# Two operations in place of three for the layer norms of an early-fusion embedding kernel

## The chip, the cores and the metric

The kernel runs on one core of one Trainium2 chip. The metric is the device time of one execution in microseconds (us); each figure for a kernel is the median of several executions. A core has five engines, each with its own in-order queue of instructions: TensorE (PE, matrix products; its weight loads are shown as PEld), VectorE (DVE), ScalarE (ACT), GpSimd (POOL), and SyncE (SP), which here only issues DMA transfers. They wait for one another through semaphores.

## The reference

Eight batches of 256 image tokens and 128 text tokens, 256 wide, pass through four stages. Only the first two matter here.

- Token stage: an attention-free mixing of the image tokens, `y = sigmoid(q) * (ew @ (ek * v)) / (ew @ ek)`, then `h = y @ out_w + out_b + x` and a layer norm: `(h - mu) * rsqrt(var + 1e-5) * ln_g + ln_b`.
- Text stage: an embedding and four transformer layers. Each layer has attention with 16 heads of width 16, `h = layernorm(h + attention) * g1 + be1`, then `layernorm(h + relu(h @ w1 + b1) @ w2 + b2) * g2 + be2`.
- After that a causal pooled attention over all 384 tokens of a batch, and a mixture of eight experts with two chosen per token and a fixed capacity.

All values are float32.

## The kernel before

The program is a row of blocks, one per stage, and each engine's queue is written out by hand: the order of the calls in a block is the order in which that engine runs them. A block ends when all its engines have ended.

**Token stage** (`tok_phase`). A loop over the eight batches t, each in two row tiles of 128 tokens (tt = 0, 1). TensorE projects a batch (L315), mixes it over the tokens (L323), transposes the gated result (L330) and projects it out (L337). VectorE's order in iteration t is `gate(t, 0)`, `weigh(t + 1, 0)`, `gate(t, 1)`, `weigh(t + 1, 1)`, `norm(t - 1, 0)`, `residual(t, 0)`, `norm(t - 1, 1)`, `residual(t, 1)`. `gate` (L510 to L512) makes the sigmoid's quotient, `weigh` (L504) multiplies the keys' exponentials, which ScalarE makes, with the values. `residual` adds the input (L517), takes mean and variance with `bn_stats` and `bn_aggr` (L519, L521) and, behind the second row tile, adds epsilon for both (L523). POOL raises this to the power -0.5 (L305). `norm`, one batch later, subtracts the mean and multiplies by the root (L531), multiplies by gamma (L532) and adds beta (L533).

**Text stage** (`txt_phase`). Eight steps t, two for each layer, since a step takes four of the eight batches (j = 0 to 3). A step has eight slots of attention; slot sl needs the row maxima of its scores. `row_max(t, sl)` on VectorE takes them (L1101, L1104, L1105), TensorE transposes them in `shift_columns` (L755), ScalarE copies the result, and TensorE recomputes the scores by key with the shift (L745, L750; L724 are the scores by query). ScalarE takes the exponentials, TensorE multiplies them with the values (L793), VectorE transposes the heads' outputs in `heads_out` (L1109 to L1114), TensorE projects them (L801). Between the slots TensorE runs the feed-forward part of the step before, u = t - 1 (L822 up, L833 down), and at the end the next step's projections.

Each batch has two layer norms, one after the attention (`residual1`, `norm1`) and one after the feed-forward part (`residual2`, `norm2`). Both residuals add (L1131, L1146) and call `stats` (L1117 to L1120); POOL makes the root (L644 for the first norm, L656 for the second); `norm` (L1123 to L1125) finishes. VectorE's order in a step is: `row_max(t, 3)`, `heads_out(t, 0)`, `residual2(u, 0)`; `row_max(t, 4)`, `residual1(t, 0)`, `residual2(u, 1)`, `norm1(t, 0)`; `row_max(t, 5)`, `heads_out(t, 1)`, `norm2(u, 0)`, `residual2(u, 2)`; `row_max(t, 6)`, `residual1(t, 1)`, `norm2(u, 1)`, `residual2(u, 3)`, `norm1(t, 1)`; `row_max(t, 7)`, `norm2(u, 2)`, `norm2(u, 3)`, `heads_out(t, 2)`, `residual1(t, 2)`, `heads_out(t, 3)`, `norm1(t, 2)`; then the copies of the next step's keys with `residual1(t, 3)` and `norm1(t, 3)` between them. In the first step, which has no step before it, preparations of bias rows for the third stage stand in their place. Behind the last step come `residual2` and `norm2` of step 7, mixed with the statistics of the third stage; its last entries are `norm2(7, 2)` and `norm2(7, 3)`.

An instruction in a `Chain` increments a semaphore, and VectorE waits for it before it goes on (`ch.link`). That orders a write and the read that follows it. Instructions without a link may follow one another more closely.

Of the kernel before, what the change touches and what calls it, by code (L numbers as in the profile page):

```python
# [12 lines left out]
ALU = mybir.AluOpType  # L13
# [9 lines left out]
TPB = (L_TOK + L_TXT) // P  # L23
# [10 lines left out]
START = 64  # L34
# [143 lines left out]
def Hst(Hs, tile, c=None):  # L178

    x = Hs[:, bass.ds(tile, 1), :].rearrange("p o d -> p (o d)")  # L180
    return x if c is None else x[:, c * P:(c + 1) * P]
# [46 lines left out]
def tok_phase(s, made):  # L228
    sem = s["sem"]
    if made is None:  # L230
        names = ["tw_load", "tb_load", "tm_load", "tw_mask", "tw_exp", "tw_tr", "tw_ready", "x_loaded0", "x_loaded1", "proj_done", "tokact_done", "ekv_done",
                 "mix_done", "y_done", "yt_tr", "yt_done", "o_done", "tvar_done", "trstd_done", "tok_out",
                 "tok_chain", "waited", "tz_scaled"]
        return {n: sem(n) for n in names}
    g = made
    nc, a, K, ident, Hs, ps, sb = s["nc"], s["a"], s["K"], s["ident"], s["Hs"], s["ps"], s["sb"]
# [6 lines left out]
    gb = sb("tok_gb", [P, 2, D])  # L243
# [7 lines left out]
    Z = sb("tok_z", [P, 2, 2, D])  # L251
# [13 lines left out]
    with blk:  # L265
# [230 lines left out]
        def _(dve):  # L496
# [17 lines left out]
            def residual(t, tt):  # L514
                u = t % 2
                dve.wait_ge(g["o_done"], START + 2 * t + tt + 1)
                nc.vector.tensor_tensor(out=Z[:, u, tt, :], in0=ps[:, 7, 0:D], in1=XR[:, u, tt, :], op=ALU.add).then_inc(g["tz_scaled"], 1)  # L517
                dve.wait_ge(g["tz_scaled"], START + 2 * t + tt + 1)
                ch.link(nc.vector.bn_stats(ST[:, u, tt, :], Z[:, u, tt, :]))  # L519
                dve.sem_inc(g["waited"], 1)  # L520
                ch.link(nc.vector.bn_aggr(MV[:, u, tt, :], ST[:, u, tt, :]))  # L521
                if tt == 1:
                    nc.vector.tensor_scalar(out=VE[:, u, :], in0=MV[:, u, :, 1], scalar1=EPS, scalar2=None, op0=ALU.add).then_inc(g["tvar_done"], 1)  # L523

            def norm(t, tt):
                u = t % 2
                if t < 0:
                    return
                dve.wait_ge(g["trstd_done"], START + t + 1)
                z = Z[:, u, tt, :]  # L530
                ch.link(nc.vector.tensor_scalar(out=z, in0=z, scalar1=MV[:, u, tt, 0:1], scalar2=RS[:, u, tt:tt + 1], op0=ALU.subtract, op1=ALU.mult))  # L531
                ch.link(nc.vector.tensor_tensor(out=z, in0=z, in1=gb[:, 0, :], op=ALU.mult))  # L532
                nc.vector.tensor_tensor(out=Hst(Hs, t * TPB + tt), in0=z, in1=gb[:, 1, :], op=ALU.add).then_inc(g["tok_out"], 1)  # L533

            dve.wait_ge(g["tm_load"], START + 32)
            nc.vector.tensor_tensor(out=wb[:], in0=wb[:], in1=msk[:].bitcast(U8), op=ALU.mult).then_inc(g["tw_mask"], 1)
# [36 lines left out]
def txt_phase(s, made):  # L573
    sem = s["sem"]
    if made is None:
        names = ["ids_loaded", "ids_chain", "ids_ready", "sw_emb", "emb_ready", "w_loaded0", "w_loaded1", "aids_ready", "ones_set",
                 "h_tr", "ht_done", "qk_mm", "q_done", "q2_done", "k_done", "k2_done", "v_mm", "v_done", "s_mm", "shift_done", "shift_tr", "shiftT_done", "strips_mm",
                 "st_mm", "exp_done", "pv_mm", "heads_read", "heads_done", "wc_mm", "z1_done", "var1_done", "rstd1_done", "h1_done", "h1b_done",
                 "h1_tr", "h1t_done", "ff1_mm", "ff1_done", "ff2_mm", "z2_done", "var2_done", "rstd2_done", "txt_out",
                 "txt_chain", "txt_waited"]  # L580
        return {n: sem(n) for n in names}
    g = made
    nc, a, K, ident, Hs, ps, sb = s["nc"], s["a"], s["K"], s["ident"], s["Hs"], s["ps"], s["sb"]
# [37 lines left out]
    def tile_of(t, j):  # L621
        return (t % 2) * (G * TPB) + j * TPB + 2

    def w_of(t):
        return W[(t // 2) % 2]
# [7 lines left out]
    with blk:  # L633
# [450 lines left out]
        def _(dve):  # L1084
# [31 lines left out]
            def stats(z, i, j, t, count):  # L1116
                ch.link(nc.vector.bn_stats(ST[:, i, j, :], z))  # L1117
                dve.sem_inc(g["txt_waited"], 1)
                ch.link(nc.vector.bn_aggr(MV[:, i, j, :], ST[:, i, j, :]))
                nc.vector.tensor_scalar(out=VE[:, i, j:j + 1], in0=MV[:, i, j, 1:2], scalar1=EPS, scalar2=None, op0=ALU.add).then_inc(g[count], 1)  # L1120

            def norm(z, i, j, ga, be, to, count):
                ch.link(nc.vector.tensor_scalar(out=z, in0=z, scalar1=MV[:, i, j, 0:1], scalar2=RS[:, i, j:j + 1], op0=ALU.subtract, op1=ALU.mult))  # L1123
                ch.link(nc.vector.tensor_tensor(out=z, in0=z, in1=ga, op=ALU.mult))
                nc.vector.tensor_tensor(out=to, in0=z, in1=be, op=ALU.add).then_inc(g[count], 1)  # L1125

            def residual1(t, j):
                dve.wait_ge(g["wc_mm"], START + G * t + j + 1)
# [5 lines left out]

            def norm1(t, j):
                dve.wait_ge(g["rstd1_done"], START + G * t + j + 1)
                norm(Z[:, j, :], 0, j, w_of(t)["vec"][:, 1, :], w_of(t)["vec"][:, 2, :], Z[:, j, :], "h1_done")

            def residual2(t, j):
                if t < 0:  # L1140
# [9 lines left out]
            def norm2(t, j):  # L1150
                if t < 0:
                    return
                dve.wait_ge(g["rstd2_done"], START + G * t + j + 1)
                norm(H1B[:, t % 2, j, :], 1, j, w_of(t)["vec"][:, 3, :], w_of(t)["vec"][:, 4, :], Hst(Hs, tile_of(t, j)), "txt_out")

            def scale_attn_weights():
                dve.wait_ge(mg["aw_load"], START + 16 * 13)
# [1016 lines left out]
```

## Time and profile before

| | |
|---|---|
| time, median of 3 runs | 1421.44 us (1421.1 to 1422.78) |
| the profiled execution: time, span of its trace | 1420.84 us, 1418.8 us |
| granted TensorE clock, mean over the span | 0.936 of full speed (2.4 GHz) |
| busy in the span: PE, DVE, ACT, POOL | 1230.9, 759.5, 514.3, 254.1 us |
| token stage, text stage | to 138 us, 138 to 720 us |

The span runs from the first instruction to the last. A busy time is that of an engine in the whole span; what an engine waits for in one stage is read from that stage's rows.
### The profile page before, as it was taken

Reading aid. Unit: us, or ns where it says so; the run is one execution under the profiler, and the core shown is the slowest. Engines: PE = TensorE matmul, PEld = TensorE weight load, DVE = VectorE, ACT = ScalarE, POOL = GpSimd, SP = SyncE. Lnnn points to the kernel's source line nnn. Section 1 sums busy time; section 2 is a strip of 40 time slices with the busy share of each in tenths; the row PEclk is TensorE's granted clock in tenths of the full one; section 3 lists DMA queues with packets and bytes.
Section 4 is the critical chain, followed back from the end, with each engine's and each line's share of the span. In section 5 each row is a group of like instructions: output and inputs, shape, how many; then the busy total and the mean of one; then the engine's idle time right before and its main releaser. Section 6 shows DMA issues by size and latency. Waiting matters only on the chain. (4 is left out here: it accounts for less than half of the span.)

```text
span 1418.8 us, 19470 instructions
## 1 busy us (share of the span) xinstructions
PE 1230.9 (87%) x7230; PEld 860.3 (61%) x7230; DVE 759.5 (54%) x1928; ACT 514.3 (36%) x1135; POOL 254.1 (18%) x256
## 2 busy tenths in 40 slices
PE   5888789998989898989889988976389999999990
PEld 3555445555556464646635544544279999999990
DVE  2787654747565656566524455554246455554620
ACT  1123234343343433343324434422245445363520
POOL 2200010101010111111110022223203233232331
PEclk9899679999999999999989999996599999999996
DMA  3154000003000300000061001101333444435224
GB/s 79 35 153 133 1 1 1 1 1 108 1 1 1 109 1 1 1 1 1 1 259 42 12 35 34 45 34 57 88 91 69 107 79 98 106 72 138 26 25 106
DMA packets 57725, 76.41 MB, mean 54 GB/s; under 512 B 11360, under 2 KB 51552, under 8 KB 57056
## 3 DMA queue, kind: packets, MB, share of 16 engines
q1 hardware_dynamic: 44080, 57.94, 13.8%
q0 software_dynamic: 11904, 15.31, 6.4%
q10 hardware_dynamic: 1648, 1.90, 0.5%
q8 instruction: 59, 0.97, 0.3%
q14 instruction: 34, 0.28, 0.1%
HBM read 49.62 MB, written 28.66 MB: 55 GB/s over the span
## 5 line engine op out<-in xcount | busy, mean ns | idle before, releaser
L1975 POOL DMA_INDIRECT mixed_rows<-shared,token_of x64 | 105.8, 1653 | 290.0 <-DMA mixed_rows<-shared,token_of 194.6
L1101 DVE TENSOR_REDUCE neg_max<-banks 128x8 f32<-128x1024 f32 x64 | 78.2, 1222 | 129.2 <-PE banks L724 126.5
L2015 PE MATMUL banks<-w_proj_hi,gelu_hi 128*120 128x256 f32 x512 | 144.2, 282 | 1.4 <-DVE shared L2069 1.4
L2015 PE MATMUL banks<-w_proj_hi,gelu_lo 128*120 128x256 f32 x512 | 143.2, 280 | 0.0
L2015 PE MATMUL banks<-w_proj_lo,gelu_hi 128*120 128x256 f32 x512 | 142.8, 279 | 0.0
L2050 ACT ACTIVATE hidden<-banks 128x480 f32<-128x480 f32 x128 | 71.5, 559 | 167.2 <-issue 159.1
L2103 DVE TENSOR_TENSOR gelu_lo<-hidden,gelu_hi 128x480 fp32r<-128x480 f32 x128 | 84.4, 659 | 88.4 <-ACT gelu_hi L2052 88.4
L996 ACT ACTIVATE probsT<-banks 128x512 f32<-128x512 f32 x128 | 69.5, 595 | 159.2 <-PE banks L750 159.2
L822 PE MATMUL banks<-h1T,w 128*128 128x512 f32 x224 | 103.9, 606 | 3.9 <-ACT h1T L1000 3.4
L833 PE MATMUL banks<-w,ff1T 128*128 128x256 f32 x448 | 106.2, 385 | 0.0
L2000 PE MATMUL banks<-x_expertT_hi,w_fc_hi 128*128 128x480 f32 x256 | 98.6, 385 | 5.4 <-issue 5.4
L745 PE MATMUL banks<-qT_masked,kT 32*128 32x256 f32 x512 | 95.6, 451 | 5.1 <-ACT shiftT L989 5.1
L1464 PE MATMUL banks<-shared,a_gT 128*128 128x512 f32 x192 | 99.5, 642 | 0.0
L2000 PE MATMUL banks<-x_expertT_hi,w_fc_lo 128*128 128x480 f32 x256 | 99.0, 387 | 0.0
L2000 PE MATMUL banks<-x_expertT_lo,w_fc_hi 128*128 128x480 f32 x256 | 98.5, 385 | 0.0
L2015 PEld LDWEIGHTS banks<-w_proj_hi,gelu_hi 128*120 128x120 f32 x512 | 92.9, 181 | 1.6 <-DVE shared L2069 1.6
L2015 PEld LDWEIGHTS banks<-w_proj_hi,gelu_lo 128*120 128x120 f32 x512 | 93.0, 182 | 0.0
L2015 PEld LDWEIGHTS banks<-w_proj_lo,gelu_hi 128*120 128x120 f32 x512 | 92.9, 182 | 0.0
L724 PE MATMUL banks<-kT_masked,qT 32*128 32x256 f32 x504 | 92.2, 443 | 0.5
L833 PEld LDWEIGHTS banks<-w,ff1T 128*128 128x128 f32 x448 | 81.8, 190 | 15.8 <-issue 4.4
L2069 DVE TENSOR_SCALAR shared<-banks,weight_of 120x256 f32<-120x256 f32 x64 | 30.9, 484 | 90.1 <-PE banks L2015 90.1
L2052 ACT ACTIVATE gelu_hi<-hidden 128x480 fp32r<-128x480 f32 x128 | 77.5, 605 | 4.1
(264 smaller groups left out, 2299.0 us busy)
## 6 DMA issues: line engine op xcount, KB each, us to landing
w<-in_L_txt_W SPq DMA_DIRECT2D x8, 1024.0 KB, 8.3
w_raw<-in_L_ffn_c_fc SPq DMA_DIRECT2D x8, 1024.0 KB, 6.7
w_raw<-in_L_ffn_c_proj SPq DMA_DIRECT2D x8, 1024.0 KB, 8.1
dispatched<-zero_rows SPq DMA_DIRECT2D x4, 1950.0 KB, 18.0
shared<-dispatched SPq DMA_DIRECT2D x16, 487.5 KB, 4.8
mixed_rows<-hidden SPq DMA_DIRECT2D x24, 128.0 KB, 1.8
tok_x<-in_x SPq DMA_DIRECT2D x8, 256.0 KB, 3.5
out<-mixed_rows SPq DMA_DIRECT2D x2, 768.0 KB, 7.5
```

Source lines behind the costliest of these rows:

```text
L724: return nc.tensor.matmul(ps[:, BA + i % 2, (i // 2) * 256:(i // 2 + 1) * 256], QT[r:r + 32, c, j * P:(j + 1) * P], K2[r:r + 32, c, j, :, ...
L745: nc.tensor.matmul(ps[:, BB + i % 2, (i // 2) * 256:(i // 2 + 1) * 256], KT[r:r + 32, c, j * P:(j + 1) * P], Q2[r:r + 32, c, j, :, :].rear ...
L822: last = nc.tensor.matmul(ps[:, BD[m % 2], :], w_of(t)["w1"][:, c, m * P:(m + 1) * P], h1T[:, c, :], start=(c == 0), stop=(c == DC - 1))
L833: last = nc.tensor.matmul(ps[:, BD[j % 2], 0:D], F1T[:, m, j * P:(j + 1) * P], w_of(t)["w2"][:, m, :], start=(m == 0), stop=(m == MC - 1))
L1101: ch.link(nc.vector.tensor_reduce(out=NM[:], in_=ps[:, BA:BA + 2, :].rearrange("p b (i l) -> p (b i) l", i=4), op=ALU.max, axis=AX.X, nega ...
L1464: last = nc.tensor.matmul(ps[:, bank, :], GT[:, j, c, :], W[:, c, 2 * i:2 * i + 2, :].rearrange("p i n -> p (i n)"), start=False, stop=(c ...
L1975: pool.indirect_dma_start(out=s["acc"], out_offset=bass.IndirectOffsetOnAxis(ap=TI[:, n % RING, t:t + 1], axis=0), in_=YO[:, n % 2, t, :], ...
L2000: last = nc.tensor.matmul(ps[:, FCB[m % 4], 0:HALF], FC[e % 2][x][:, c, m * P:(m + 1) * P], XT[y][:, h, c, :], start=((c, x, y) == (0, 0, ...
L2015: last = nc.tensor.matmul(ps[0:CT, 5 + t % 2, 0:D], GH[x][:, h, m, t * CT:(t + 1) * CT], PJ[e % 2][y][:, m, :], start=((m, x, y) == (0, 0, ...
L2050: nc.scalar.activation(G4[:, m % 4, :], ps[:, FCB[m % 4], 0:HALF], ACT.Gelu).then_inc(g["gelu_done"], 1)
L2052: nc.scalar.activation(GH[0][:, h, m, :], G4[:, m % 4, :], ACT.Copy).then_inc(g["g_hi"], 1)
L2103: nc.vector.tensor_tensor(out=GH[1][:, n % 2, m, :], in0=G4[:, m % 4, :], in1=GH[0][:, n % 2, m, :].bitcast(F32), op=ALU.subtract).then_in ...
```

## The change

The three operations of a norm become two. The first, `(z - mean) * gamma`, needs no root and is issued in the residual, right behind the variance. The second, `(...) * root + beta`, stays where `norm` stands. Both are `scalar_tensor_tensor`. The two links inside a norm go; a new semaphore orders the first operation and the second (`tcentered` in the token stage, `c1_done` and `c2_done` in the text stage), which adds a wait ahead of the second. The third stage's norms are not touched.

```diff
 # tok_phase, VectorE
                 if tt == 1:
                     nc.vector.tensor_scalar(out=VE[:, u, :], in0=MV[:, u, :, 1], scalar1=EPS, scalar2=None, op0=ALU.add).then_inc(g["tvar_done"], 1)
+                nc.vector.scalar_tensor_tensor(out=Z[:, u, tt, :], in0=Z[:, u, tt, :], scalar=MV[:, u, tt, 0:1], in1=gb[:, 0, :], op0=ALU.subtract, op1=ALU.mult).then_inc(g["tcentered"], 1)
...
                 dve.wait_ge(g["trstd_done"], START + t + 1)
-                z = Z[:, u, tt, :]
-                ch.link(nc.vector.tensor_scalar(out=z, in0=z, scalar1=MV[:, u, tt, 0:1], scalar2=RS[:, u, tt:tt + 1], op0=ALU.subtract, op1=ALU.mult))
-                ch.link(nc.vector.tensor_tensor(out=z, in0=z, in1=gb[:, 0, :], op=ALU.mult))
-                nc.vector.tensor_tensor(out=Hst(Hs, t * TPB + tt), in0=z, in1=gb[:, 1, :], op=ALU.add).then_inc(g["tok_out"], 1)
+                dve.wait_ge(g["tcentered"], START + 2 * t + tt + 1)
+                nc.vector.scalar_tensor_tensor(out=Hst(Hs, t * TPB + tt), in0=Z[:, u, tt, :], scalar=RS[:, u, tt:tt + 1], in1=gb[:, 1, :], op0=ALU.mult, op1=ALU.add).then_inc(g["tok_out"], 1)
...
 # txt_phase, VectorE: at the end of stats, and norm
+                ga = w_of(t)["vec"][:, 1 + 2 * i, :]
+                nc.vector.scalar_tensor_tensor(out=z, in0=z, scalar=MV[:, i, j, 0:1], in1=ga, op0=ALU.subtract, op1=ALU.mult).then_inc(g[("c1_done", "c2_done")[i]], 1)
...
-                ch.link(nc.vector.tensor_scalar(out=z, in0=z, scalar1=MV[:, i, j, 0:1], scalar2=RS[:, i, j:j + 1], op0=ALU.subtract, op1=ALU.mult))
-                ch.link(nc.vector.tensor_tensor(out=z, in0=z, in1=ga, op=ALU.mult))
-                nc.vector.tensor_tensor(out=to, in0=z, in1=be, op=ALU.add).then_inc(g[count], 1)
+            def norm(z, i, j, t, to, count):
+                dve.wait_ge(g[("c1_done", "c2_done")[i]], START + G * t + j + 1)
+                be = w_of(t)["vec"][:, 2 + 2 * i, :]
+                nc.vector.scalar_tensor_tensor(out=to, in0=z, scalar=RS[:, i, j:j + 1], in1=be, op0=ALU.mult, op1=ALU.add).then_inc(g[count], 1)
```

## Rows read from the trace of the kernel before

**Rows 1.** Busy time by stretch: span, each engine's busy us (instructions), clock, DMA.

```profile
205.00:660.00 455.00, 430.95 (x2996) 252.11 (x2996) 270.42 (x657) 174.43 (x381) 48.06 (x77) 0.99 0.06 18
```

**Rows 2.** Waits of TensorE, 140 to 720 us: total us, times, longest.

```profile
PE banks L755 <- DVE shift_parts L1105: 29.0, 19, 5.1
PE banks L793 <- DVE heads_raw L1109: 6.5, 6, 1.3
PE banks L807 <- DVE z L1125: 1.4, 1, 1.4
```

**Rows 3.** Timeline of TensorE, step 4: start, duration, instruction [idle before].

```profile
454.74 0.23 PE L755 MATMUL banks<-ident_bf,shift_parts 128*128 128x128 bf16 x1 [0.30 <-DVE shift_parts L1105]
467.91 0.23 PE L755 MATMUL banks<-ident_bf,shift_parts 128*128 128x128 bf16 x1 [1.64 <-DVE shift_parts L1105]
471.01 0.64 PE L793 MATMUL banks<-probsT,v_ones 128*32 128x128 f32 x16 [1.04 <-DVE heads_raw L1109]
```

**Rows 4.** Groups of VectorE by line: count, busy us, mean ns, idle before.

```profile
L1124 DVE TENSOR_TENSOR z<-z,w_vec 128x256 f32<-128x256 f32 x32 | 13.6, 426 | 1.1
L1123 DVE TENSOR_SCALAR z<-z,txt_mv,txt_rs 128x256 f32<-128x256 f32 x32 | 12.8, 399 | 2.5 <-POOL txt_rs L644 2.1
L1748 DVE SCALAR_TENSOR_TENSOR a_weighted_k<-a_e,a_recip,a_mixed 128x256 f32<-128x256 f32 x24 | 11.6, 484 | 0.9
```

**Rows 5.** Timeline of VectorE: norm1 of step 4 and its successor; third stage.

```profile
451.80 0.41 DVE L1123 TENSOR_SCALAR z<-z,txt_mv,txt_rs 128x256 f32<-128x256 f32 x1
453.04 1.22 DVE L1101 TENSOR_REDUCE neg_max<-banks 128x8 f32<-128x1024 f32 x1
...
789.13 0.48 DVE L1748 SCALAR_TENSOR_TENSOR a_weighted_k<-a_e,a_recip,a_mixed 128x256 f32<-128x256 f32 x1
789.54 0.15 DVE L1747 RECIPROCAL a_recip<-a_sum 128x1 f32<-128x1 f32 x1
```

**Rows 6.** Timeline, token stage: a middle batch; ahead of the last batch's gate.

```profile
99.67 0.42 DVE L504 TENSOR_TENSOR tok_ek<-banks,tok_ek 128x256 f32<-128x256 f32 x1 [0.62 <-ACT tok_xr L440]
122.03 0.17 DVE L523 TENSOR_SCALAR tok_ve<-tok_mv 128x2 f32<-128x2 f32 x1
124.83 0.44 PE L330 MATMUL banks<-consts,tok_y 128*128 128x128 f32 x2 [0.64 <-DVE tok_y L512]
```

**Rows 7.** Timeline, first text step: norm1(0, 0) and the shift of slot 5.

```profile
167.55 0.41 DVE L1123 TENSOR_SCALAR z<-z,txt_mv,txt_rs 128x256 f32<-128x256 f32 x1 [0.74 <-POOL txt_rs L644]
173.27 0.29 PE L755 MATMUL banks<-ident_bf,shift_parts 128*128 128x128 bf16 x1 [4.89 <-DVE shift_parts L1105]
```

**Rows 8.** Timeline of VectorE, step 4, around slots 4 and 7.

```profile
445.74 1.22 DVE L1101 TENSOR_REDUCE neg_max<-banks 128x8 f32<-128x1024 f32 x1 [0.55 <-PE banks L724]
463.65 0.42 DVE L1146 TENSOR_TENSOR h_b<-banks,h_b 128x256 f32<-128x256 f32 x1 [0.51 <-PE banks L833]
466.21 1.22 DVE L1101 TENSOR_REDUCE neg_max<-banks 128x8 f32<-128x1024 f32 x1
470.25 0.71 DVE L1109 STREAM_TRANSPOSE heads_raw<-banks 128x512 f32<-128x512 f32 x1
```

**Rows 9.** Timeline, end of the text stage.

```profile
717.83 0.66 POOL L656 TENSOR_TENSOR txt_rs<-txt_ve,consts 128x1 f32<-128x1 f32 x1 [2.90 <-DVE txt_ve L1120]
719.81 0.42 DVE L1125 TENSOR_TENSOR hidden<-h_b,w_vec 128x256 f32<-128x256 f32 x1
720.81 1.09 PE L1452 MATMUL banks<-consts,a_u 128*128 128x128 f32 x4 [4.50 <-PEq L633]
```

**Rows 10.** Busy time by stretch, behind slot 7 of three steps.

```profile
261.00:266.00 5.00, 4.74 (x35) 2.96 (x35) 4.27 (x11) 1.28 (x4) 0.00 (x0) 0.66 0.00 0
537.00:542.00 5.00, 3.96 (x37) 2.54 (x37) 3.71 (x9) 2.03 (x6) 0.00 (x0) 0.91 0.02 3
542.00:547.00 5.00, 5.00 (x33) 3.79 (x32) 1.81 (x6) 1.54 (x5) 0.55 (x1) 0.75 0.00 0
681.00:686.00 5.00, 5.00 (x19) 3.95 (x16) 0.28 (x1) 2.03 (x4) 0.00 (x0) 0.65 0.00 0
```

More of the change, by code:

```diff
@@ L232, in tok_phase @@
                  "mix_done", "y_done", "yt_tr", "yt_done", "o_done", "tvar_done", "trstd_done", "tok_out",
-                 "tok_chain", "waited", "tz_scaled"]
+                 "tok_chain", "waited", "tz_scaled", "tcentered"]
         return {n: sem(n) for n in names}
@@ L579, in txt_phase @@
                  "h1_tr", "h1t_done", "ff1_mm", "ff1_done", "ff2_mm", "z2_done", "var2_done", "rstd2_done", "txt_out",
-                 "txt_chain", "txt_waited"]
+                 "c1_done", "c2_done", "txt_chain", "txt_waited"]
         return {n: sem(n) for n in names}
@@ L1120, in stats @@
                 nc.vector.tensor_scalar(out=VE[:, i, j:j + 1], in0=MV[:, i, j, 1:2], scalar1=EPS, scalar2=None, op0=ALU.add).then_inc(g[count], 1)
-            def norm(z, i, j, ga, be, to, count):
-                ch.link(nc.vector.tensor_scalar(out=z, in0=z, scalar1=MV[:, i, j, 0:1], scalar2=RS[:, i, j:j + 1], op0=ALU.subtract, op1=ALU.mult))
-                ch.link(nc.vector.tensor_tensor(out=z, in0=z, in1=ga, op=ALU.mult))
-                nc.vector.tensor_tensor(out=to, in0=z, in1=be, op=ALU.add).then_inc(g[count], 1)
+                ga = w_of(t)["vec"][:, 1 + 2 * i, :]
[4 more added lines that the diff above has]
+                nc.vector.scalar_tensor_tensor(out=to, in0=z, scalar=RS[:, i, j:j + 1], in1=be, op0=ALU.mult, op1=ALU.add).then_inc(g[count], 1)
             def residual1(t, j):
@@ L1136, in norm1 @@
                 dve.wait_ge(g["rstd1_done"], START + G * t + j + 1)
-                norm(Z[:, j, :], 0, j, w_of(t)["vec"][:, 1, :], w_of(t)["vec"][:, 2, :], Z[:, j, :], "h1_done")
+                norm(Z[:, j, :], 0, j, t, Z[:, j, :], "h1_done")
             def residual2(t, j):
@@ L1153, in norm2 @@
                 dve.wait_ge(g["rstd2_done"], START + G * t + j + 1)
-                norm(H1B[:, t % 2, j, :], 1, j, w_of(t)["vec"][:, 3, :], w_of(t)["vec"][:, 4, :], Hst(Hs, tile_of(t, j)), "txt_out")
+                norm(H1B[:, t % 2, j, :], 1, j, t, Hst(Hs, tile_of(t, j)), "txt_out")
             def scale_attn_weights():
```

## The prediction

> **What bounds the kernel now.** I read the busy shares by stretch first. Between 205 and 660 us, the middle of the text stage, TensorE (PE) is busy for 431 of 455 us at a granted clock of 0.99, VectorE (DVE) for 270 [rows 1]. So TensorE bounds this stage, and a change on VectorE is worth only what it takes out of TensorE's idle time. Next the waits: the reader sees that over the whole text stage TensorE's longest waits are for VectorE, 29.0 us in 19 waits for the row shifts (L755), 6.5 us in six for the head transposes (L793), 1.4 us in one for a normalised row (L807) [rows 2]. Then the timeline of one step: three waits, 0.30, 1.64 and 1.04 us [rows 3]. The first two stand in each of the steps t = 1 to 7, the third in steps 2 to 6 and, 1.3 us long, in step 7. All three stand behind normalisations on VectorE's in-order queue: norm1(t, 0) ahead of row_max(t, 5); norm1(t, 1) ahead of row_max(t, 7); norm2(u, 2) and norm2(u, 3) ahead of heads_out(t, 2).
>
> **The price of one normalisation.** Today's three operations take 399 + 426 + 426 ns (the beta addition like the gamma multiply) [rows 4]. From the start of the first to the start of the next unchained instruction it is 453.04 - 451.80 = 1.24 us [rows 5]. The new form, two operations on two tiles and a scalar per partition, is on VectorE already, at the same size and with both tiles in SBUF: 484 ns [rows 4]; its unchained successor starts 0.41 us after it [rows 5]. In place it does not occur before. From below, it cannot be under the multiply of two tiles without a scalar, 426, or 0.36 from start to start; from above, it does the work of two of today's, 399 + 426 = 0.83. I take 0.41, since the nearest row differs only in where its output goes. A pair in sequence then costs 0.82, 0.42 less than today; a norm whose first half was done earlier costs 0.41, 0.83 less. (At 0.36 the sum below would be 1.7 us larger; the upper end is rival 4.)
>
> The two chained links that go with each norm are a part of that: the follower of an unchained operation starts 0.07 us before its end [rows 5]. The Trainium skill (VectorE: DVE Perf Modes, "The DRAIN you can't avoid") says in effect that a semaphore after each operation costs nothing, since the next one waits for the pipe either way. By that the pair would cost 0.97 against 1.25, a gain of 0.28, and the sum below would be 13.4 in place of 15.5; the overlap in the trace speaks for the larger one.
>
> **Part by part.**
> Token stage. norm is shorter, but what follows it, residual, waits for TensorE. The new first operation of row tile tt = 1 stands behind the variance and ahead of the next batch's gate, so the gate starts 0.41 later. In a middle batch the instruction after the gate, the weighing L504, is idle for 0.62 us until ScalarE has its input [rows 6]: this hides 0.41 there (without that cover it would be 0.4 for each of six batches). Before the last batch nothing hides it: its gate follows directly on the variance at 122.03, and TensorE waits 0.64 for its product [rows 6]. Cost 0.4. The tail itself, norm(7, 0) and norm(7, 1), is worth nothing: VectorE then still stands idle for the text scores. POOL's reciprocal root waits only for the variance, which is issued ahead of the new operation; no DMA is added or moved.
>
> First text step (t = 0). norm1 starts when POOL has the root, after 0.74 us of idle time [rows 7]. The new first half lies in that idle time, so norm1 shrinks from 1.24 to 0.41. Behind it stand the bias preparations and then row_max(0, 5), for which TensorE waits 4.89 [rows 7]; the same again ahead of row_max(0, 7), with the longest wait of all, 5.1 [rows 2]. Two gains of 0.83: 1.7.
>
> Steps 1 to 7. At row_max(t, 5) the chain is residual2(u, 1), its new first half, norm1(t, 0): 0.42 less. The wait is 0.30 [rows 3], to which comes the 0.1 to 0.2 by which L755 otherwise overlaps the matmul ahead of it; I take 0.42 (0.30 would make the sum 0.8 smaller). At row_max(t, 7) residual2(u, 3) starts on TensorE's word, after 0.51 of idle time [rows 8], so it moves forward with TensorE, and the pair behind it is again 0.42 shorter; of 1.64 us some 1.2 stays. Twice 0.42 in seven steps: 5.9. At L793, norm2(u, 2) and norm2(u, 3) stand between row_max(t, 7) at 466.21 and the transpose at 470.25 [rows 8]; both now have their first half done before row_max, so the transpose comes 1.66 earlier, more than the wait. All of the six waits goes: 6.5 [rows 2]. Next is then TensorE itself.
>
> What the added halves delay: row_max(t, 4), behind residual2(u, 0), has 0.55 of idle time [rows 8] for 0.41; row_max(t, 6) has a shortened norm2 ahead of it; heads_out(t, 3) and the copy of the plain keys come 0.41 later, but TensorE comes to them only behind projections of the next step. Uncovered, each would cost up to 0.4 a step.
>
> End of the text stage. norm1(7, 2) now needs 0.48 to its end against 1.24 and the 0.07 of overlap, out of the 1.4 us wait [rows 2]: 0.8. Last, norm2(7, 2) and norm2(7, 3): today the second ends at 719.81 + 0.42 = 720.23, and the next stage's first matmul, after 4.50 us of idle time, starts at 720.81 [rows 9]. Now the first half of tile 3 and norm2(7, 2) fit into the time of POOL's root, which ends at 717.83 + 0.66 = 718.49 [rows 9]; then some 0.1 of signalling and 0.48: 719.1. Gain 1.1, and every later stage moves with it.
>
> Sum of these: 0.4 - 1.7 - 5.9 - 6.5 - 0.8 - 1.1 = -15.6, 15.5 unrounded.
>
> **The clock.** After the waits ahead of slot 7 TensorE's clock fell in three of seven steps: 0.66 over 261 to 266; 0.91 and 0.75 over 537 to 547; 0.65 over 681 to 686 [rows 10]. Time lost there is 5 us times (1 - clock): 1.7, then 0.45 + 1.25 = 1.7, and 1.75. Each time TensorE had just stood idle for the 1.64 us or more, and in the latter two then for the 1.04 or 1.3. Of this idle time less than half stays. I take it that the first two drops go (-3.4) and the last, in the step that has no projections to fill it, stays. The Trainium skill (TensorE: Matmul & The Clock Gate, "HAM oscillation") names idle gaps as the cause of such a fall; these rows agree.
>
> The profiled execution took 1420.84 us (span 1418.8 and 2.0 around it); minus 15.5 and 3.4 is 1401.9. The median of the runs, 1421.44, is 0.6 higher: 1402.5.
>
> **Rivals.**
> 1. No clock drop goes: 1421.4 - 15.5 = 1405.9. For it: equal waits bring a drop in some steps and not in others, so more than the wait decides. Against: every drop here follows such a wait.
> 2. All three go: another 1.75 [rows 10], 1400.7 or a little less.
> 3. Drops in all seven steps, since a shorter step moves where its waits fall. Four more at 1.7 than today: 1405.9 + 6.8 = 1412.7. For it: 1.2 us of idle time stays at L755. Against: the second wait, which followed closely, is gone.
> 4. The new form is dearer in place; say it takes s from start to start. A step then changes by 2 x (2s - 1.24) at the two row_max and gains 2 x (1.24 - s), at most 1.04, at L793. At s = 0.83 both are 0.82 to 0.84, and what is left is small: nothing gained (1420 to 1422). From there on it is slower. At s = 1.0: 1.52 - 0.48 = 1.04 in seven steps, 7.3; in the token stage 0.38 beyond the cover in six batches and 1.0 in the last, 3.3; less some 1.2 in the first step and at the end: 9.4, or 1430.8. For it: no row has it in place. Against: today's multiply writes in place and takes 426 [rows 4].
>
> **Chances.** Forecast 0.42, first rival 0.25, second 0.11, third 0.12, the fourth 0.05 for nothing gained and 0.04 for slower; 0.01 is left for a greater gain. The range reaches from below the second rival to the third: 1396 to 1412. A measurement of this kernel tells about 0.2% (2.8 us) from no change: faster 0.91, within it 0.05, slower 0.04.
>
> **What would show it.** In the profile after: the new operation at about 484 ns, 160 times; the 0.30 before L755 gone and the 1.64 near 1.2; no wait of L793 for the head transpose; the waits in the first step at 4.1 and 4.3; the idle time of L504 near 0.2; the next stage 1.1 us sooner behind the last down-projection; a clock of 1.00 behind slot 7. It is wrong if the new operation takes over 0.6 us, or if in place of VectorE an equally long wait for ScalarE stands before the shift matmuls.

## The result, and the profile after

The changed kernel takes 1400.26 us (median of 4 runs, 1399.8 to 1403.46), the kernel before beside it 1422.11 (4 runs, 1421.1 to 1425.64): a ratio of 0.9851, 95% interval [0.9837, 0.9865]. The forecast was 1402.5. The profiled execution took 1400.52 us against 1420.84, a gain of 20.3 where 18.9 was forecast for it; its span is 1398.6 us and its mean clock 0.935.

Line numbers after: the shift transpose L755 is L754, the head product L793 is L792, the h1 transposes L807 are L806; the new first operation is L1121 (L524 in the token stage), the second L1126 (L532). First the busy row of the page, then the groups of VectorE by line (count, busy us, mean ns, idle before).

```profile
PE 1229.4 (88%) x7230; PEld 859.8 (61%) x7230; DVE 730.1 (52%) x1848; ACT 514.3 (37%) x1135; POOL 263.5 (19%) x256
```

```profile
L1121 DVE SCALAR_TENSOR_TENSOR h_b<-h_b,txt_mv,w_vec 128x256 f32<-128x256 f32 x32 | 15.2, 476 | 0.1
L1126 DVE SCALAR_TENSOR_TENSOR z<-z,txt_rs,w_vec 128x256 f32<-128x256 f32 x32 | 15.0, 468 | 1.3 <-POOL txt_rs L643 1.3
L524 DVE SCALAR_TENSOR_TENSOR tok_z<-tok_z,tok_mv,tok_gb 128x256 f32<-128x256 f32 x16 | 8.2, 511 | 0.3
L532 DVE SCALAR_TENSOR_TENSOR hidden<-tok_z,tok_rs,tok_gb 128x256 f32<-128x256 f32 x16 | 7.6, 477 | 0.6 <-POOL tok_rs L305 0.6
```

PE's busy time hardly moves (1230.9 to 1229.4), VectorE's falls by 29.4 us; the time fell because VectorE's share of it stood in front of TensorE. The new form costs 468 to 511 ns here, near the 484 of the row that the forecast took [rows 4]. What counts is the distance between starts. VectorE's timeline in step t = 4 (start, duration, instruction), around row_max(4, 4) and row_max(4, 7):

```profile
445.26 0.47 DVE L1121 SCALAR_TENSOR_TENSOR h_b<-h_b,txt_mv,w_vec 128x256 f32<-128x256 f32 x1
445.66 0.47 DVE L1126 SCALAR_TENSOR_TENSOR z<-z,txt_rs,w_vec 128x256 f32<-128x256 f32 x1
446.06 1.21 DVE L1100 TENSOR_REDUCE neg_max<-banks 128x8 f32<-128x1024 f32 x1
...
458.38 0.48 DVE L1126 SCALAR_TENSOR_TENSOR z<-z,txt_rs,w_vec 128x256 f32<-128x256 f32 x1
458.77 1.22 DVE L1100 TENSOR_REDUCE neg_max<-banks 128x8 f32<-128x1024 f32 x1
...
460.32 0.88 DVE L1126 SCALAR_TENSOR_TENSOR hidden<-h_b,txt_rs,w_vec 128x256 f32<-128x256 f32 x2
461.11 0.71 DVE L1108 STREAM_TRANSPOSE heads_raw<-banks 128x512 f32<-128x512 f32 x1
```

Each new operation takes 0.40 from start to start (445.26, 445.66, 446.06) where 0.41 was forecast, and a pair 0.79 to 0.80 against 1.24 [rows 5]. The two norm2 (460.32, two instructions in one row) take 0.79 together ahead of the heads' transpose.

TensorE's waits in the text stage (total us, times, longest), then its timeline at slot 7 of step 4, idle time in brackets:

```profile
PE banks L754 <- DVE shift_parts L1104: 18.8, 13, 2.6
PE banks L744 <- ACT shiftT L988: 5.1, 8, 0.7
...
PE banks L806 <- DVE z L1126: 0.5, 1, 0.5
```

```profile
460.47 0.23 PE L754 MATMUL banks<-ident_bf,shift_parts 128*128 128x128 bf16 x1 [1.19 <-DVE shift_parts L1104]
...
462.46 0.64 PE L792 MATMUL banks<-probsT,v_ones 128*32 128x128 f32 x16
```

Against [rows 2, 3]: L754 falls from 29.0 us in 19 waits to 18.8 in 13, no wait for VectorE is left ahead of L792, and the h1 wait falls from 1.4 to 0.5. Of the three waits of a step the 0.30 and the 1.04 are gone and 1.64 is 1.19. At most 0.2 of what is left at slot 7 is the norms': TensorE's last score product ends at 458.58 and row_max starts at 458.77; the rest is row_max itself.

The token stage (TensorE ahead of batch 1's product, VectorE's L504 in a middle batch, TensorE ahead of the last batch's product), the first text step (norm1(0, 0), then the shifts of slots 5 and 7) and the end:

```profile
51.22 0.44 PE L330 MATMUL banks<-consts,tok_y 128*128 128x128 f32 x2 [2.21 <-DVE tok_y L512]
99.59 0.42 DVE L504 TENSOR_TENSOR tok_ek<-banks,tok_ek 128x256 f32<-128x256 f32 x1 [0.23 <-ACT tok_xr L440]
125.15 0.44 PE L330 MATMUL banks<-consts,tok_y 128*128 128x128 f32 x2 [1.03 <-DVE tok_y L512]
169.20 0.48 DVE L1126 SCALAR_TENSOR_TENSOR z<-z,txt_rs,w_vec 128x256 f32<-128x256 f32 x1 [0.45 <-POOL txt_rs L643]
174.08 0.29 PE L754 MATMUL banks<-ident_bf,shift_parts 128*128 128x128 bf16 x1 [2.13 <-DVE shift_parts L1104]
188.92 0.23 PE L754 MATMUL banks<-ident_bf,shift_parts 128*128 128x128 bf16 x1 [2.62 <-DVE shift_parts L1104]
699.16 0.73 POOL L655 TENSOR_TENSOR txt_rs<-txt_ve,consts 128x1 f32<-128x1 f32 x1 [2.72 <-DVE txt_ve L1119]
699.39 1.02 DVE L1126 SCALAR_TENSOR_TENSOR hidden<-h_b,txt_rs,w_vec 128x256 f32<-128x256 f32 x2
700.99 0.84 PE L1453 MATMUL banks<-consts,a_u 128*128 128x128 f32 x4 [3.34 <-PEq L632]
```

Busy time by stretch, after (columns as in [rows 1]): behind slot 7 of steps 1, 5 and 7. Before, the clock of these stretches was 0.66, 0.75 to 0.91 and 0.65 [rows 10].

```profile
260.00:265.00 5.00, 4.64 (x42) 3.27 (x43) 2.80 (x8) 2.77 (x8) 0.00 (x0) 1.00 0.01 2
527.00:532.00 5.00, 4.83 (x43) 3.44 (x44) 2.64 (x7) 2.78 (x9) 0.00 (x0) 1.00 0.02 3
663.00:668.00 5.00, 5.00 (x19) 3.84 (x20) 0.14 (x1) 2.03 (x4) 0.00 (x0) 0.66 0.00 0
```

The gain, cut at TensorE's landmarks (first shift of a step, first matmul of the third stage), beside the forecast's terms:

| stretch | before | after | change | forecast |
|---|---|---|---|---|
| to the first shift of step 0 | 140.41 | 140.72 | +0.3 | +0.4 |
| step 0 | 74.25 | 73.96 | -0.3 | -1.7 |
| step 1 to the last shift of step 7 | 461.11 | 445.89 | -15.2 | -14.5 |
| from there to the h1 transposes of norm1(7, 2) | 15.49 | 12.27 | -3.2 | -2.1 |
| from there to the third stage | 29.55 | 28.15 | -1.4 | -1.1 |
| the rest of the span | 698.0 | 697.6 | -0.4 | 0 |

(The forecast's 14.5 is 5.9 at the two row_max, 5 x 1.04 = 5.2 at L793, 3.4 of clock; the sixth wait of L793, 1.3, and norm1(7, 2), 0.8, fall into the next stretch.)

### The profile page after: what moved, and what is told of

Read it like the earlier page. It is cut to its first block and busy times, and to the rows that moved or that the text cites. A ratio compares the mean times of both kernels' runs of the same rounds, so it can differ in the third digit from the quotient of the medians.

```text
span 1398.6 us, 19465 instructions
## 1 busy us (share of the span) xinstructions
PE 1229.4 (88%) x7230; PEld 859.8 (61%) x7230; DVE 730.1 (52%) x1848; ACT 514.3 (37%) x1135; POOL 263.5 (19%) x256
## 5 line engine op out<-in xcount | busy, mean ns | idle before, releaser
L2104 DVE TENSOR_TENSOR gelu_lo<-hidden,gelu_hi 128x480 fp32r<-128x480 f32 x128 | 84.3, 659 | 88.3 <-ACT gelu_hi L2053 88.3
```

Of the source, the lines that this page charges most:

```text
L2104: nc.vector.tensor_tensor(out=GH[1][:, n % 2, m, :], in0=G4[:, m % 4, :], in1=GH[0][:, n % 2, m, :].bitcast(F32), op=ALU.subtract).then_in ...
```

## The experiments

Times are medians; ratios are to runs of the kernel before on the same chip, with 95% intervals. Its own runs spread over 1411 to 1426 us, so ratios and traces are compared rather than medians. A step is measured from the first shift of one step to that of the next; without a fall of the clock it is 68.72 us before and 66.70 after.

**One part alone.** `e1_token_only` has the new norm in the token stage only, `e2_text_only` in the text stage only.

```diff
 # e1: the text stage's norm as before; e2: the token stage's norm as before
-                nc.vector.scalar_tensor_tensor(out=z, in0=z, scalar=MV[:, i, j, 0:1], in1=ga, op0=ALU.subtract, op1=ALU.mult).then_inc(...)
...
+                ch.link(nc.vector.tensor_scalar(out=z, in0=z, scalar1=MV[:, i, j, 0:1], scalar2=RS[:, i, j:j + 1], op0=ALU.subtract, op1=ALU.mult))
+                ch.link(nc.vector.tensor_tensor(out=z, in0=z, in1=ga, op=ALU.mult))
+                nc.vector.tensor_tensor(out=to, in0=z, in1=be, op=ALU.add).then_inc(g[count], 1)
```

> Only the token stage has the new norms; the text stage keeps its three operations. Theory P (phase): the new norms cost 0.3 to 0.4 us at the end of the token stage, and the first text step, which starts that much later, loses another 1.2 to 1.6 us in its slots 0 to 3, ahead of its first norm, since TensorE's clock falls at another place there; so the shift transposes of slot 3 come 1.5 to 2.0 us later than before, and the time is 0.4 to 2.5 us above before. Rival N (the loss in the first step comes from the new norms of that step): slot 3 comes 0.3 to 0.4 us later than before and the time is before plus 0.4, within 0.3.

> Only the text stage has the new norms; the token stage keeps its three operations. Theory P (phase): the first text step starts as before and keeps its clock, slot 3 comes within 0.2 us of before, and the step gains the 1.7 us forecast; with 18 us from the other steps and the end the time is 1398 to 1400, which is 0.4 to 2.5 us under the changed kernel. Rival N: the first step gains 0.3 to 0.5 us as in the changed kernel, and the time is 1399.5 to 1400.5, the changed kernel less 0.4.

Measured: e1 1423.39 us, 1.0017 [1.0000, 1.0034]; e2 1398.76 us, 0.9844 [0.9817, 0.9871]. So the whole gain is the text stage's, and the token part costs a little if anything. e1's ratio, 2.4 us above before, lies in the range of theory P, but its trace does not bear P out: the first shift comes at 141.76 (before: 140.41), so what it loses it loses in the token stage, and slots 0 to 3 take 18.14 us, as before (18.18). In e2 the first step takes 72.18, 2.07 less than before, with these waits ahead of slots 5 and 7 (forecast 4.1 and 4.3):

```profile
172.58 0.23 PE L755 MATMUL banks<-ident_bf,shift_parts 128*128 128x128 bf16 x1 [4.14 <-DVE shift_parts L1105]
...
187.35 0.29 PE L755 MATMUL banks<-ident_bf,shift_parts 128*128 128x128 bf16 x1 [4.45 <-DVE shift_parts L1105]
```

The gains of the first step are thus there when TensorE comes as early as before (e9, below, has 4.15 and 4.28).

**The form, the place and the links, each by itself.** `e3_fused_not_moved` has the two new operations, both where norm stood, with one link between (e3 and e5 do it in both stages; the code shown is that of the text stage). `e4_linked` is the changed kernel with a wait behind every new operation. `e5_moved_three_ops` moves the first half but leaves it as two operations.

```diff
 # e3
+                ch.link(nc.vector.scalar_tensor_tensor(out=z, in0=z, scalar=MV[:, i, j, 0:1], in1=ga, op0=ALU.subtract, op1=ALU.mult))
                 nc.vector.scalar_tensor_tensor(out=to, in0=z, scalar=RS[:, i, j:j + 1], in1=be, op0=ALU.mult, op1=ALU.add).then_inc(g[count], 1)
 # e4, behind the first and the second operation (so too in the token stage)
+                dve.wait_ge(g[("c1_done", "c2_done")[i]], START + G * t + j + 1)
...
+                dve.wait_ge(g[count], START + G * t + j + 1)
 # e5, in place of the first operation
+                ch.link(nc.vector.tensor_scalar(out=z, in0=z, scalar1=MV[:, i, j, 0:1], scalar2=None, op0=ALU.subtract))
+                nc.vector.tensor_tensor(out=z, in0=z, in1=ga, op=ALU.mult).then_inc(g[("c1_done", "c2_done")[i]], 1)
```

> Two operations in place of three, but both where the norm stands, behind the root, with a link between them: 0.48 + 0.03 + 0.41 = 0.92 us a norm against 1.24. Theory Q (both parts of the edit count, each by what stands on the path): 0.32 at each of the two row maxima and 0.64 of the 1.04 at the head transpose in a step, 1.28 in seven steps, 9.0; 0.6 in the first step, 0.6 at the end, 0.3 at the last attention norm: 10.5, and up to 3.4 from clock drops that go: 1408 to 1412. Rival R (VectorE's busy time is what counts): 1400 to 1402, as with the move. Rival S (only the half moved ahead of the root counts): 1419 to 1422.

> The changed kernel with a wait behind each of the two operations, so that the next one on VectorE starts only when it has ended. Theory L (a link costs the overlap): a pair takes 1.02 us in place of 0.82, so both row maxima on the path come 0.2 us later, 0.4 in seven steps, 2.8; with 0.2 to 0.4 elsewhere: 3.0 us above the changed kernel, 1402.5 to 1404. Rival D (the pipe has to empty either way, a semaphore is free): the time of the changed kernel, within 0.5 us.

> Three operations as before, but the first two (minus mean; times gamma) stand ahead of the root, in the residual; only the third stands where the norm stood. Theory Q (each part counts by what stands on the path): the moved part takes 0.72 us in place of 0.41, so both row maxima come 0.3 us later than in the changed kernel, 4.3 in seven steps, and 0.5 to 1 in the token stage; the head transpose is as early as there: 1404 to 1406.5. Rival R (the number of operations, VectorE's busy time, counts): the time of before, 1418 to 1422.

| kernel | us | ratio | step | waits at slots 5, 7, heads |
|---|---|---|---|---|
| changed | 1400.26 | 0.9851 [0.9837, 0.9865] | 66.70 | 0, 1.19, 0 |
| e3 | 1400.76 | 0.9865 [0.9840, 0.9891] | 67.40 | 0, 1.31, 0.39 |
| e4 | 1405.44 | 0.9900 [0.9877, 0.9922] | 67.31 | 0.15, 1.49, 0 |
| e5 | 1410.75 | 0.9927 [0.9913, 0.9940] | 67.36 | 0.18, 1.51, 0 |

VectorE's timelines show why, one fence each, ahead of row_max(4, 4) in e3 (one pair, one link) and ahead of row_max(4, 5) in e4 and e5:

```profile
446.07 0.47 DVE L1122 SCALAR_TENSOR_TENSOR z<-z,txt_mv,w_vec 128x256 f32<-128x256 f32 x1
446.58 0.48 DVE L1124 SCALAR_TENSOR_TENSOR z<-z,txt_rs,w_vec 128x256 f32<-128x256 f32 x1
446.99 1.22 DVE L1099 TENSOR_REDUCE neg_max<-banks 128x8 f32<-128x1024 f32 x1
```

```profile
448.30 0.47 DVE L1123 SCALAR_TENSOR_TENSOR h_b<-h_b,txt_mv,w_vec 128x256 f32<-128x256 f32 x1
448.81 0.48 DVE L1129 SCALAR_TENSOR_TENSOR z<-z,txt_rs,w_vec 128x256 f32<-128x256 f32 x1
449.33 1.22 DVE L1102 TENSOR_REDUCE neg_max<-banks 128x8 f32<-128x1024 f32 x1
```

```profile
446.00 0.34 DVE L1123 TENSOR_SCALAR h_b<-h_b,txt_mv 128x256 f32<-128x256 f32 x1
446.38 0.43 DVE L1124 TENSOR_TENSOR h_b<-h_b,w_vec 128x256 f32<-128x256 f32 x1
446.72 0.48 DVE L1129 SCALAR_TENSOR_TENSOR z<-z,txt_rs,w_vec 128x256 f32<-128x256 f32 x1
447.12 1.22 DVE L1102 TENSOR_REDUCE neg_max<-banks 128x8 f32<-128x1024 f32 x1
```

With a wait behind it, the same operation takes 0.51 to 0.52 to the next start (448.30, 448.81, 449.33) instead of 0.40: a link costs 0.11, and in e4 a step 0.6. That a link costs something held, and that a semaphore is free did not; the price was higher than theory L's (0.4 a step, 1402.5 to 1404 us; measured 0.6 and 1405.44). In e5 the first half takes 0.72 (446.00 to 446.72) instead of 0.40.

e3's text stage came out as forecast: it ends at 706.7, 14.1 earlier than before and 5.7 later than after, since L793's wait stays at 0.39 in six steps and both row_max stand 0.1 later. Its total did not: theory Q asked for 1408 to 1412, and 1400.76 lies where rival R (VectorE's busy time counts) had it. But its third stage ran 5.7 us shorter than the changed kernel's (287.7 against 293.5, up to the experts' columns, TensorE's first transposes for the experts), though nothing in it differs. The clock by stretch, 20 to 30 us into that stage, of the changed kernel and of e3:

```profile
721.00:731.00 10.00, 9.36 (x27) 4.84 (x27) 2.43 (x8) 3.21 (x10) 0.00 (x0) 0.83 0.68 285
```

```profile
726.00:736.00 10.00, 9.25 (x32) 5.02 (x31) 3.85 (x11) 4.19 (x13) 0.00 (x0) 1.00 0.75 313
```

In a second profile of the changed kernel (below) the clock stays at 1.00 here too, and the stage is as short as e3's, so it is no property of e3. In the other 12 of the 14 profiles the clock falls 20 to 22 us into the stage, which then takes 292.7 to 295.0. Only 2 to 3 us of the difference arise in the first 27 us; where the rest comes from stays open. So the times alone do not tell e3 from the changed kernel (ratios 0.9865 against 0.9851 and, below, 0.9822 and 0.9860). What the move ahead of the root is worth rests on the traces: 0.70 us a step, and an end of the text stage at 706.7 against 701.0 to 702.9 in three profiles of the changed kernel.

e5 missed its forecast by 4 us above; a step costs what was asked for, but in step 5 of the profiled execution the clock fell again behind slot 7 (72.14 us for the step against 67.36).

**The waits at slot 7 and the clock.** `e6_h1_first` puts TensorE's transposes of the second h1 half ahead of the slot's shift, to fill the wait that is left. `e7_pad_row_max` adds one idle operation of the new form ahead of row_max(t, 7) in steps 1 to 7, which brings the first wait back but not the second; `e8_pad_both` adds four more behind it, which brings both back.

```diff
 # e6, TensorE
+                h1_columns(t, 1)
                 shift_columns(t, 7)
-                h1_columns(t, 1)
 # e7: pad(u, 1) alone; e8: both
+                pad(u, 1)
                 row_max(t, 7)
+                pad(u, 4, 1)
                 norm2(u, 2)
```

> The changed kernel with one more edit, on TensorE's queue: the transposes of the normalised row (h1_columns of tile 1) stand ahead of the shift transpose of slot 7 and not behind it, so they lie in the 1.2 us in which TensorE waits there. Theory F (that wait is latency of the row maximum, and any work that is ready fills it): 0.3 to 0.4 us in seven steps, 2.1 to 2.8 under the changed kernel, 1397 to 1398.5. Rival G (TensorE then waits for ScalarE's copy of the shift instead, 0.6 us behind the transpose): the time of the changed kernel, within 0.7 us, and a new wait at the first scores of slot 7.

> The changed kernel with one idle operation of 0.48 us (its result is used by nothing) ahead of row_max of slot 7 in steps 1 to 7, which brings the wait there back to about 1.6 us; the wait for the head transpose stays away. Theory C (the fall of the clock needs both waits close together): the clock behind slot 7 stays 1.00 and the cost is 0.41 in seven steps, 2.9: 1402.5 to 1404. Rival E (the one wait of 1.6 us is enough): three of seven steps lose another 1.7, 1406 to 1409, and rows of 0.66 to 0.75 are seen behind slot 7 in some of steps 1 to 6.

> Steps 1 to 7 get one idle operation of the new form ahead of row_max(t, 7), as in the run before, and four more behind it, ahead of norm2(u, 2). Priced at 0.40 us each, the four bring the head transposes 1.6 later, so that both waits of the kernel before stand at slot 7 again: about 1.6 before the row shifts and some 1.0 before the head transposes; all else stays changed. The steps cost 7 x (0.4 + 1.0) = 9.8 us more than the changed kernel by their waits alone. Theory C (the two waits together are what makes TensorE's clock fall behind slot 7): the clock falls again behind slot 7 in two to four of the steps 1 to 7 beyond the last one, at 1.7 us each: 1412 to 1417 us. Rival E (the falls of the kernel before were chance, or hang on the step's length): the clock stays at 1.00 behind slot 7 in steps 1 to 6: 1409 to 1411.

Measured: e6 1398.35 us, 0.9842 [0.9828, 0.9856]; e7 1404.81, 0.9902 [0.9876, 0.9928]; e8 1412.31, 0.9951 [0.9928, 0.9973]. In e6 the wait falls from 1.19 to 0.97 and the step only to 66.59, so the rival (little gained) is nearer than 0.3 to 0.4 a step. e6's time lies in theory F's range, but on its own chip the unaltered changed kernel took 1395.78 (after_again, below), so the times show no gain. The shift comes when row_max is done, whatever TensorE does meanwhile; behind it the scores by key start 1.14 us later instead of 1.25 (458.21 to 459.35; changed kernel 460.47 to 461.72), and that is the step's gain. Rival G's new wait for ScalarE's copy of the shift is not in the trace: TensorE is not idle ahead of these scores. Why no more than 0.11 of the transposes' 0.2 us is saved stays open.

Neither median decides. e7's lies between the ranges of theory C and rival E: four of its six runs took 1402.5 to 1405.2, two 1411.9 and 1413.1. e8's falls between two groups of its own runs: six at 1408.5 to 1410.5, where rival E had it, with a mean clock of 0.936 to 0.939, and six at 1414.2 to 1417.7, where theory C had it, with 0.929 or 0.930; the profile is of the second group. But e8's trace refutes theory C's mechanism. The shift of step 1 and the busy time by stretch from there (columns as in [rows 1]), first e7:

```profile
259.27 0.23 PE L755 MATMUL banks<-ident_bf,shift_parts 128*128 128x128 bf16 x1 [1.58 <-DVE shift_parts L1105]
```

```profile
259.00:264.00 5.00, 4.73 (x43) 3.34 (x44) 2.71 (x7) 2.61 (x8) 0.00 (x0) 1.00 0.01 2
```

Then e8, with the two stretches behind its shift:

```profile
261.61 0.23 PE L755 MATMUL banks<-ident_bf,shift_parts 128*128 128x128 bf16 x1 [1.58 <-DVE shift_parts L1105]
```

```profile
261.00:266.00 5.00, 4.39 (x29) 2.46 (x29) 4.60 (x13) 1.40 (x5) 0.00 (x0) 0.60 0.00 0
266.00:271.00 5.00, 5.00 (x20) 3.50 (x16) 0.00 (x0) 1.75 (x4) 0.00 (x0) 0.50 0.00 0
```

Up to this shift the two programs do not differ (the second pad comes later), the wait is the same, and the clock falls in one and not in the other, right behind the first wait and before the second could come. So the first wait can be enough, and at the same length it is so in some steps only. The same was there in the kernel before: in step 1 the clock fell at the end of the first wait [rows 10], and no second wait came. (In step 5 it fell only behind the second.) Over all profiles, steps 1 to 6:

| wait ahead of slot 7 | kernels | steps with a fall of the clock |
|---|---|---|
| 1.63 to 1.65 | before, e1 | 4 of 12 |
| 1.58 to 1.59 | e7, e8 | 3 of 12 |
| 1.49 to 1.52 | e4, e5 | 1 of 12 |
| 1.31 | e3 | 0 of 6 |
| 1.18 to 1.19 | changed (3 profiles), e2 | 0 of 24 |
| 0.96 to 0.97 | e6, e9 (2 profiles) | 0 of 18 |

Eight of 36 steps at 1.49 us or more, none of 48 below. Each fall cost TensorE 1.7 us (six of them) or 5.1 us (in step 1 of e8 and step 5 of e5). What decides within a length stays open.

The table leaves out step 7, which has no projections behind its shift and a wait for ScalarE 0.9 us behind it. There the clock fell in 13 of the 14 profiles, with first waits of 1.12 to 2.23 us. In e6 and e9 the first was 1.12 or 1.13 and the second 0.71 or 0.72, and it fell in all three profiles; so a short first wait alone does not keep the clock up. e6, with the stretch behind:

```profile
657.98 0.23 PE L754 MATMUL banks<-ident_bf,shift_parts 128*128 128x128 bf16 x1 [1.12 <-DVE shift_parts L1104]
658.92 0.70 PE L744 MATMUL banks<-qT_masked,kT 32*128 32x256 f32 x4 [0.71 <-ACT shiftT L988]
```

```profile
660.00:665.00 5.00, 5.00 (x29) 3.65 (x22) 0.52 (x2) 1.91 (x4) 0.00 (x0) 0.66 0.00 0
```

**Chance in the clock, and the parts joined.** `after_again` and `after_third` are the changed kernel, unaltered, timed and profiled again. `e9_text_h1_first` and `e9_again` join e2 and e6: the token stage as before, the text stage as changed, h1_columns ahead of the shift.

> The changed kernel once more, beside the others. Theory V (the loss of 1.6 us in slots 0 to 3 of the first text step is an accident of the clock in one execution): those slots take what they took before, 18.2 us from the shift of slot 0 to that of slot 3, and the text stage ends 1 to 1.6 us sooner behind the token stage than in the first trace. Rival W (it belongs to this kernel): 19.7 us again. The time is 1399 to 1402 by either.

> The changed kernel, unaltered, beside the next kernel on the same chip. Theory W (its first four slots are slow because of what the change made of them): slots 0 to 3 of the first text step take 19.7 us a third time. Rival V (the clock's rise there falls early or late by chance): 17.4 to 18.3 in some executions of this kernel too. In either case no fall of the clock behind slot 7 of steps 1 to 6, where the wait is 1.2.

> A version meant to beat both kernels: the text stage as changed, the token stage as before, and TensorE's transposes of the second h1 half (h1_columns(t, 1)) ahead of the row shift of slot 7. Theory S (the three findings add up): the first text step gains 1.7 in full as with the text part alone, the token tail costs nothing, the steps run at 66.6: 1396 to 1399 us, a ratio of 0.982 to 0.985. Rival N (the first step's clock takes the gain back whatever the token stage is): 1398.5 to 1401, with slots 0 to 3 of the first step at 19.7 and not 18.2 us.

> Text stage as changed, token stage as before, h1_columns(t, 1) ahead of the row shift of slot 7, beside the changed kernel on the same chip. Theory S (full gain in the first step, steps at 66.6 against 66.7): 2 to 3 us faster than the changed kernel, a ratio to the kernel before lower by 0.0015 to 0.002. Rival N (no difference that can be told): within 0.1% of the changed kernel.

Measured: after_again 1395.78 us, 0.9822 [0.9800, 0.9844]; after_third 1400.55 (1398.48 to 1402.4), 0.9860 [0.9841, 0.9879]; e9_text_h1_first 1394.7, 0.9834 [0.9802, 0.9866]; e9_again, beside after_third, 1397.19 (1394.28 to 1398.33), 0.9839 [0.9825, 0.9853]. after_again came out below what either of its theories asked for (1399 to 1402), with its short third stage. The last two kernels, after_third and e9_again, share a chip and their runs do not overlap: there the joined version is 3.4 us faster than the changed kernel (2 to 3 were asked for). That it is faster in general is not shown: its two ratios, 0.9834 and 0.9839, lie among the changed kernel's three (0.9822 to 0.9860), and in the two profiles from that chip slots 0 to 3 of the first step alone differ by 3.0 us (18.80 against 15.77).

Slots 0 to 3 of the first step took 19.74 and 19.82 us in the first two profiles of the changed kernel, which spoke for a property of it. The third took 18.80, and e6, e7 and e8, the same program up to there, 19.75, 17.45 and 19.76. So the program does not settle it. The stretch 140 to 160 us in one profile each of the changed kernel, e7 and e9_again:

```profile
140.00:160.00 20.00, 15.28 (x111) 9.22 (x111) 7.22 (x17) 5.62 (x13) 0.00 (x0) 0.66 0.00 1
```

```profile
140.00:160.00 20.00, 13.24 (x116) 7.97 (x116) 9.39 (x22) 6.24 (x15) 0.00 (x0) 0.82 0.00 1
```

```profile
140.00:160.00 20.00, 14.81 (x150) 8.84 (x151) 11.19 (x24) 6.91 (x17) 0.00 (x0) 0.87 0.00 1
```

What differs is the clock, 0.66, 0.82 and 0.87, and with it how many matmuls the stretch holds (111, 116, 150; the first shift stands at 140.7, 141.5 and 140.0). In every profile the clock falls around the first shift, which waits 2.57 us, and rises again at different moments. With the old token stage the four slots took 15.77 to 18.19 (before, e2, e9 twice), with the new one 17.45 to 19.82 (the six above) and, under the old text stage, 18.14 (e1); whether the token stage's ending shifts the rise, or so few profiles differ by chance, stays open.

## Why the prediction was right, and where it was not

*The price of the form.* Right: 0.40 from start to start (0.41), 468 to 511 ns (484). Rival 4 falls. That the links' share is real was the weighed question; the Trainium skill (VectorE: DVE Perf Modes, "The DRAIN you can't avoid") says a semaphore behind each operation costs nothing. By it the links would have been worth nothing, but e4 shows 0.11 for one and 0.6 for a step: the trace decides against that sentence. The same section says that a next operation which is not held starts earlier, a half that the prediction left out; with it the trace agrees (0.40 to the next start, where the operation takes 0.47).

*Token stage.* Right in the profile compared: +0.3 (forecast +0.4), L504's idle time 0.62 to 0.23, the last batch's wait 0.64 to 1.03 [rows 6]. From batch 1's variance (L523) to the first shift every profile bears it out: 83.9 to 84.0 us in the four with the old token stage, 84.3 to 84.4 in the seven with the new one. But the whole way to the first shift took 140.0 to 140.5 and 140.7 to 142.6, +1.4 on the mean. One piece that the forecast put at nothing is batch 1, where the cover did not hold: TensorE's wait there, 2.05 before, is 2.21 here and up to 2.46 in the others. The rest arises ahead of that too, where the profiles differ in their clock, and stays open.

*First text step.* Wrong in size: -0.3 in place of -1.7. The forecast took TensorE's arrival as fixed and only shortened VectorE's chain. VectorE's chain did shorten (e2: 4.89 to 4.14 and 5.1 to 4.45, 2.07 off the step), but in the profiled execution TensorE's clock rose later in slots 0 to 3, which then took 19.74 us and not 18.18, so TensorE came later and the waits were 2.13 and 2.62. Over the five profiles of this same first step (changed kernel three times, e7, e8) it took 71.67 to 74.03, against 74.25 and 73.84 with the old one: a gain of 0.8 on the means (73.26 against 74.05), swamped by the clock's 2.4 us of spread in slots 0 to 3. From the shift of slot 3 to the end of the step it took 54.0 to 54.2 in these five and in e2, against 56.1 (before) and 55.7 (e1): 1.5 to 2.1 less. So the 1.7 is there, behind slot 3. The failed step is the tacit one that TensorE's clock ahead of those waits stays as it was.

*Steps 1 to 7.* Right, and a little small: a step gained 2.02 where 0.84 + 1.04 = 1.88 was forecast. From shift to shift, the one of slot 5 comes 0.46 sooner (0.42 was forecast), that of slot 7 another 0.46 (0.42), and the next step's first another 1.11 (1.04). In e3 the same three are 0.33, 0.33 and 0.66, where 0.32, 0.32 and 0.64 were asked for; so each edit is worth what it takes out of the queue ahead of the wait. The waits of L793 are gone, all six. The separate cover items held: no wait for row_max(t, 4), row_max(t, 6), heads_out(t, 3) or the key copies appeared.

*The clock.* The forecast's size held: the falls behind slot 7 of steps 1 and 5 went (-3.4), so rivals 1 and 3 fall. In step 7 the loss behind slot 7 went from 3.4 to 1.7 (the forecast's 1.75 was that of 5 us; the fall lasted from 677.7 to 684.5). Half of it thus went too, and that is the source of the 1.1 by which the stretch behind the last shift beat the forecast (3.2 against 2.1): in after_third, which lost 3.4 there like the kernel before, the stretch gained 1.6. after_again lost nothing there, so rival 2's "all three" is a matter of the execution. The reason given was half right. It laid two of the three falls to the two idle times together; in step 1 of the kernel before and in e8 the first alone was enough. Over steps 1 to 6 of all profiles the falls go with its length (8 of 36 steps at 1.49 us or more, 0 of 48 below); step 7 shows that its length is not all. The Trainium skill (TensorE: Matmul & The Clock Gate, "HAM oscillation") lays such falls to idle gaps, longer ones than those at slot 7. The runs agree that the falls follow idle time, and show besides that gaps this short can bring one, and that an equal gap brings one in some steps and none in others.

*The end.* Right: -1.4 against -1.1. norm2(7, 2) starts at 699.39, while POOL makes the last root (699.16 to 699.89); the last norm2 ends at 700.41, 0.52 behind the root (forecast 0.1 + 0.48), and the next stage starts at 700.99. From the root's end to that start it is 1.10 us, against 2.32 before [rows 9].

*The sum.* 18.9 forecast and 20.3 measured for the profiled executions: 0.1 + 0.7 + 1.1 + 0.3 + 0.4 more in the other lines of the table, less 1.4 in the first step. A part of the hit is thus luck: two errors of opposite sign, beside a spread between executions (5.7 us in the third stage, 2.4 in slots 0 to 3) of their size or more.

## What to carry to other kernels

Where a second engine's in-order queue stands in front of the bound engine, price an edit by start-to-start distances on that queue and by the wait each edit sits behind; work that does not need the late value (here: the root) belongs ahead of it, in idle time. Two fused operations without links in between are worth more than their busy time says: 0.40 each against 0.51 with a link. A forecast to better than 0.4% needs the clock's own spread: take more than one profile of the unchanged kernel before laying a few us to the change.

## What the runs showed of the hardware that was not expected

- A wait for a semaphore of VectorE's own previous operation costs 0.11 us (0.40 to 0.51 from start to start, 128 x 256 fp32).
- The subtract of a scalar alone takes 344 ns where the subtract and multiply by two scalars took 399 [rows 4], both 128 x 256 fp32.
- In steps 1 to 6 TensorE's clock fell behind idle times of 1.49 to 1.65 us ahead of slot 7 in 8 of 36 steps and behind 0.96 to 1.31 us in none of 48, and a fall cost 1.7 or 5.1 us. In step 7 it fell in 13 of 14, three of them behind 1.12 or 1.13 us with 0.71 or 0.72 close behind.
- The same program lost TensorE's clock 20 to 30 us into the third stage in one execution (0.83) and not in another (1.00, after_again), in which the stage was 5.8 us shorter up to the experts' columns (287.7 against 293.5). That the clock makes all of this difference is not shown.
